# Graph layer and mixture-of-experts on one core: the routing of the last tiles, the first expert slots and the weight loads of the overflow turns in another order

**Trace summary.** How to read it: one execution, slowest core, us unless ns; L and a number is a source line. 1 busy time by engine, 2 the same in 40 slices (tenths; PEclk the granted TensorE clock), 3 DMA queues, 4 the chain that set the end, 5 groups by cost and what they waited for, 6 DMA issues and landing times.

```text
span 414.7 us, 9689 instructions
## 1 busy us (share of the span) xinstructions
PE 371.4 (90%) x2942; PEld 360.5 (87%) x2942; DVE 289.6 (70%) x770; ACT 229.2 (55%) x519; POOL 114.9 (28%) x119
## 2 busy tenths in 40 slices
PE   0599899999999999599999999999999999989820
PEld 0477699999999988599999999999999999989820
DVE  5677868788888887768586666766666676576840
ACT  1233534535444557455686666766666677567840
POOL 4000000344354524332224333312233332312120
PEclk9999999999999999889999999999999999978985
DMA  8950055657575365175577685767658586675780
GB/s 263 362 188 0 23 200 210 214 208 236 195 255 180 140 218 166 55 228 131 113 174 229 148 190 123 194 153 175 147 132 194 122 216 177 118 228 179 220 259 16
DMA packets 37277, 72.36 MB, mean 174 GB/s; under 512 B 6144, under 2 KB 27008, under 8 KB 35200
## 3 DMA queue, kind: packets, MB, share of 16 engines
q1 hardware_dynamic: 30528, 63.55, 48.8%
q0 software_dynamic: 6720, 8.46, 11.2%
HBM read 56.12 MB, written 16.40 MB: 175 GB/s over the span
## 4 chain that ended last, share of the span: by engine, by line
PE 78%; DVE 7%; ACT 4%; issue 3%; DMA 3%; SPq 1%; POOL 0%; DVEq 0%; ACTq 0%; POOLq 0%
PE bank L1029 32%; PE both L1166 7%; PE both L1063 7%; PE both L1168 7%; PE both L1167 7%; PE both L1065 7%; PE both L1064 7%; DMA y_c<-ws_t 2%; PE bank L1108 2%; DVE split L911 2%; PE bank L1082 1%; DMA zg<-rows 1%; DVE split L713 1%; PE bank L1074 1%; ACT split L556 1%
## 5 line engine op out<-in xcount | busy, mean ns | idle before, releaser
L456 POOL DMA_INDIRECT out<-y_c,kept x36 | 59.3, 1648 | 101.9 <-issue 82.6
L1166 PE MATMUL both<-split,h_hi 128*128 128x256 f32 x288 | 84.5, 293 | 1.0 <-DVE h_lo L939 1.0
L575 ACT ACTIVATE h_raw<-bank,b_sb 128x256 f32<-128x256 f32 (+1 forms) x160 | 66.9, 462 | 29.1 <-PE bank L1029 27.8
L1168 PE MATMUL both<-split,h_lo 128*128 128x256 f32 x288 | 82.1, 285 | 0.0
L1167 PE MATMUL both<-split,h_hi 128*128 128x256 f32 x288 | 82.0, 285 | 0.0
L430 POOL DMA_INDIRECT rows<-zr,slot_i x32 | 45.2, 1413 | 122.8 <-DVE slot_i L780 117.9
L1063 PE MATMUL both<-split 128*128 128x258 f32 x256 | 76.2, 298 | 1.4 <-DVE self_sb L706 1.4
L1065 PE MATMUL both<-split 128*128 128x258 f32 x256 | 72.2, 282 | 0.0
L1064 PE MATMUL both<-split 128*128 128x256 f32 x256 | 72.0, 281 | 0.0
L1029 PE MATMUL bank<-zt,split 128*128 128x256 f32 (+1 forms) x480 | 63.8, 297 | 6.2 <-DVE zt L916 4.0
L1029 PEld LDWEIGHTS bank<-zt,split 128*128 128x128 f32 x480 | 62.6, 205 | 6.7 <-DVE zt L916 4.1
(11 more groups left out here) (154 smaller groups left out, 524.4 us busy)
## 6 DMA issues: line engine op xcount, KB each, us to landing
w_raw<-w SPq DMA_DIRECT2D x56, 512.0 KB, 5.2
adj_raw<-adj_t SPq DMA_DIRECT2D x16, 1024.0 KB, 5.0
rows<-zeros SPq DMA_DIRECT2D x10, 520.0 KB, 4.7
zg<-rows SPq DMA_DIRECT2D x18, 260.0 KB, 4.0
x_sb<-x SPq DMA_DIRECT2D x4, 512.0 KB, 5.4
out<-x SPq DMA_DIRECT2D x16, 128.0 KB, 1.7
b_sb<-b SPq DMA_DIRECT2D x13, 128.0 KB, 3.5
out<-y_c,kept POOLq DMA_INDIRECT x36, 4.1
```

The costliest lines, as they stand in the source:

```text
L456: pool.indirect_dma_start(out, Rows(kept[:, b, j:j + 1], 0), y_c[:, b, j, :], None, bounds_check=N - 1, oob_is_err=False, compute_op=ALU.a ...
L575: act.activation(h_raw[:, q % 2, c * SLOT:c * SLOT + n], source, ACT.Relu, bias=bias).then_inc(hid_relu, 1)
L1166: pe.matmul(o, h_hi[:, c, t], w_hi[:, d], start=(c == 0), stop=False, skip_group_check=True)
L1168: last = pe.matmul(o, h_lo[:, c, t], w_hi[:, d], start=False, stop=(c == FC - 1), skip_group_check=True)
```

**Old kernel.**

| | before |
|---|---|
| time, median of 3 | 416.05 us (415.94 to 416.46) |
| profiled execution, its own time | 416.46 us |
| span of the trace | 414.7 us |
| busy: PE / DVE / ACT / POOL | 371.4 / 289.6 / 229.2 / 114.9 us |
| moved by DMA | 72.36 MB, mean 174 GB/s |
| weight chunk loads, 512 KB each | 56, median 5.2 us from issue to landing |
| PE busy tenths, 40 slices of 10.4 us | 0599899999999999599999999999999999989820 |
| granted TensorE clock, tenths | 9999999999999999889999999999999999978985 |

**Reference program.**

```python
def gnn(h, adj, W_neigh, b_neigh, W_self, b_self):
    adj_norm = adj / (jnp.sum(adj, axis=1, keepdims=True) + 1e-05)
    return relu((adj_norm @ h) @ W_neigh.T + b_neigh + h @ W_self.T + b_self)

def ffn(x, Wg, bg, W1, b1, W2, b2):          # x: (1, 2048, 256)
    probs = softmax(xt @ Wg + bg)            # 8 experts
    top_p, top_i = top_k(probs, 2)
    top_p = top_p / top_p.sum(axis=-1, keepdims=True)
    combine = zeros((T, 8)).at[arange(T)[:, None], top_i].add(top_p)
    h = relu(einsum('td,edf->etf', xt, W1) + b1[:, None, :])
    y = einsum('etf,efd->etd', h, W2) + b2[:, None, :]
    return einsum('te,etd->td', combine, y)

x = x + gnn(layernorm(x), adj, ...)
x = x + ffn(layernorm(x), ...)
```

**Modification.**

- `SEEN` goes from 11 to 10 tiles, and the transposition of slot 0's rows within the last tile comes two of its sixteen steps earlier.
- TensorE makes the ranks of the last two tiles earlier among the second-layer products of slot 0.
- ScalarE takes the third and fourth `relu` of slot 0 and the high part of expert 1's chunk 1 ahead of the routing tails, and slot 0's exponential last.
- VectorE makes the low part of slot 1's rows before `counts`, not behind it.
- VectorE makes the low part of a fourth chunk behind `biased`, not before it.
- The loads of a unit's turn are those of the next unit, not of the one after it; the set that was loaded ahead of the turns for unit 1 is loaded in unit 0's turn. 52 chunks are loaded in place of 56.

```diff
@@ -41,7 +41,7 @@
     MAIN = 2 * SLOT
     FIXED = E * (MAIN // SLOT)
     EARLY = 2
-    SEEN = T - 5
+    SEEN = T - 6
     FIRST_SLOTS = [(h, e) for h in range(MAIN // SLOT) for e in range(EARLY)]
     MORE = (N + SLOT - MAIN) // P
     OVER = max(min(e * MORE, (TOPK * N + EARLY * SLOT - e * MAIN + e * (P - 1)) // P) for e in range(1, E + 1))
@@ -349,39 +349,42 @@
                     load_biases((e + 1) % 2, e + 1 if e + 1 < E else expert(0))
                     for f in [e + 1] if e + 1 < E else range(EARLY):
                         fill_after(f)
-                    coming = e + 2 if e + 2 < E else expert(e + 2 - E)
-                    load_weights(0, e + 2, coming)
+                    coming = e + 2 if e + 2 < E else expert(0) if e + 2 == E else None
+                    if coming is not None:
+                        load_weights(0, e + 2, coming)
                     sp.wait_ge(fill_out, 16 * (e if e + 1 < E else E))
                     rows_free(2 * e)
                     if e + 1 < E:
                         main_rows(2 * e + 2)
                     else:
                         load_rows(0, first_row(0))
-                    load_weights(1, e + 2, coming)
-                    load_weights(2, e + 2, coming)
+                    for c in (1, 2):
+                        if coming is not None:
+                            load_weights(c, e + 2, coming)
                     rows_free(2 * e + 1)
                     if e + 1 < E:
                         main_rows(2 * e + 3)
                     else:
                         load_rows(1, first_row(1))
-                    load_weights(3, e + 2, coming)
+                    if coming is not None:
+                        load_weights(3, e + 2, coming)
                 with sp.Fori(0, TURNS) as k:
                     with sp.If(k < turns):
                         for b in range(2):
                             u = 2 * k + b
+                            coming = expert(u + 1)
+                            load_weights(0, u + E + 1, coming)
                             hold(y_biased, u + FIXED)
-                            load_biases(1 - b, expert(u + 1))
-                            coming = expert(u + 2)
-                            load_weights(0, u + E + 2, coming)
+                            load_biases(1 - b, coming)
                             rows_free(u + FIXED)
                             load_rows(b, first_row(u + 2), P)
                             for c in range(1, 4):
-                                load_weights(c, u + E + 2, coming)
+                                load_weights(c, u + E + 1, coming)
                 hold(y_added[0], 32 * turns + 16 * FIXED)
                 hold(y_added[1], 16 * FIXED)
 
                 for c in range(4):
-                    hold(w_in[c], 32 * turns + 16 * (E + 2))
+                    hold(w_in[c], 32 * turns + 16 * (E + 1))
                 for b in range(2):
                     hold(b_in[b], 32 * turns + 16 * (E + 2 - 2 * b))
                     hold(row_in[b], 16 * turns + 8 * (FIXED + 2))
@@ -626,16 +629,16 @@
                 logits_in(T - 2)
                 relu(0, 1, 0, SLOT)
                 logits_in(T - 1)
+                relu(0, 2, 0, SLOT)
                 tail(T - 2, 2, T // RING - 1)
-                relu(0, 2, 0, SLOT)
                 relu(0, 3, 0, SLOT)
-                act.activation(warm[:, 1:2], ones[:, 0:1], ACT.Exp)
-                drop(0, 0, 1, SLOT)
+                high_w(1, 1, 2)
                 tail(T - 1, 3, T // RING - 1)
-                high_w(1, 1, 2)
                 high_z(1, SLOT)
                 high_w(1, 2, 2)
                 high_w(1, 3, 2)
+                act.activation(warm[:, 1:2], ones[:, 0:1], ACT.Exp)
+                drop(0, 0, 1, SLOT)
                 slot(1, 1, 1, 1, 1, (), 0)
                 slot(2, 0, 0, 2, 1, (), 0)
                 slot(3, 1, 1, 2, 1, (0, 1, 2, 3), 3)
@@ -954,11 +957,13 @@
                     for q in range(NQ):
                         hidden(s, q, n)
                     low_z(s + 1, n)
-                    for c in chunks[1:]:
+                    for c in chunks[1:3]:
                         low_w(1 - v, c, w)
                     if isinstance(s, int) and s == 1:
                         units()
                     biased(s, v, n)
+                    for c in chunks[3:]:
+                        low_w(1 - v, c, w)
 
                 def pair(k):
 
@@ -993,8 +998,8 @@
                 placed(T - 1)
                 low_w(1, 0, 1)
                 low_w(1, 1, 1)
+                low_z(1, SLOT)
                 counts()
-                low_z(1, SLOT)
                 coefs(0, 0, iota_e[:, 0:1], SLOT)
                 low_w(1, 2, 1)
                 low_w(1, 3, 1)
@@ -1123,10 +1128,10 @@
                     if back >= 2:
                         logits(i - 2)
                     if first:
-                        aggregate(b, T // 2, 3 * T // 4)
+                        aggregate(b, T // 2, T // 2 + 2)
                         pe.wait_ge(zt_r_sb, T - 2)
                         transpose_slot(0, 0, 1)
-                        aggregate(b, 3 * T // 4, T - 2)
+                        aggregate(b, T // 2 + 2, T - 2)
                     else:
                         aggregate(b, T // 2, T - 2)
                     if back >= 3:
@@ -1186,11 +1191,12 @@
                 for c in range(FC):
                     if c == 1:
                         logits(T - 1)
-                    if c == 3:
+                    if c == 2:
                         ranks(T - 2, 0)
+                    if c == FC - 2:
+                        ranks(T - 1, 1)
                     last = second(0, c, 0, SLOT)
                 last.then_inc(y_ps, 1)
-                ranks(T - 1, 1)
                 pe.wait_ge(hot_used, T)
                 pe.matmul(bank[5][:, 0:E], others[:], mask[:, 1, :], start=False, stop=True,
                           skip_group_check=True).then_inc(rank_ps, 1)
```

**Predicted.** TensorE was taken to wait at the passage from tiles to slots, then be full until about 365 us, so gains should reach the end. 3.3 + 2 - 2.1 = 3.2 us faster gave 412.9 us, range 410.2 to 416.4.

**Outcome.** Slower: a run takes 1.6% more time than it did.

| | before | changed |
|---|---|---|
| time, median of 12 runs each on one chip | 416.29 us (412.47 to 420.36) | 421.93 us (420.45 to 423.7) |
| span of the profiled execution | 414.7 us | 419.9 us |
| ratio | | 1.016 (1.0132 to 1.0187) |
| moved by DMA | 72.36 MB | 70.26 MB |

What follows compares the result with a forecast made beforehand.

Steps and rivals of the forecast that it cites:

- The gain at the passage from tiles to slots: Where TensorE waits for slot 1's rows and the first rows from DRAM: earlier placing, low part, ranks and rows save 3.3 us.
- placing right behind the last hidden part: End of the last tile: ranks come earlier, so placing follows at once, taking 1.6 of 1.83 us away.
- `counts` behind the low part of slot 1: At the passage: slot 1's low part follows the two weight parts (172.11) instead of starting at 173.09, saving 0.98 us.
- earlier ranks and rows: Ranks of the tile before, and rows one tile earlier: perhaps 0.7 of the 0.9 us of waiting and of the placing.
- the charge of 0.7 us for each of three units: Units at the end: chunks 1 to 3 issued only when the unit's coefficients are made; costs 2.1 us in all.
- The strongest way to the other side: Units at the end: third chunk 2 us late each, four units cost 8 us, about 418.7 us; slower at all 0.15.
- The 2 us for `biased` ahead of a fourth low part: Passage between the two turns and the end: `biased` no longer stands behind a fourth low part, about 2 us gained.

**Why the prediction was wrong.**

I forecast 412.9 us, 3.2 us faster, with a range up to 416.4; measured were 421.93 us, 1.6% slower. **The main cause of the outcome is the new place of the weight loads in the units of 128 rows: chunks 1 to 3 of the next unit's weights are issued only behind the current unit's coefficients, land after ScalarE is ready for them, and hold up the next unit.** With the old place put back alone, the changed kernel took 409.41 us; with the new place put alone into the kernel before, the time rose to 430.03 us.

- **The gain at the passage from tiles to slots: right, and too small.** I counted 3.3 us: 1.6 for placing right behind the last hidden part, 0.98 for `counts` behind the low part of slot 1, 0.7 for earlier ranks and rows. The low part was done 3.49 us earlier, and the two traces divide that nearly as forecast: the last hidden part ended 0.65 us earlier, the gap of 1.83 us in front of the placing is gone, and so is the 0.98 us in front of the low part. This is read from the traces; the moves were not tried one by one. The 0.65 us came with the ranks of the tile before the last, whose placing started at 163.48 in place of 164.12 us. Rows one tile earlier gave nothing that shows: TensorE waited for them 0.9 us before and 1.5 us after. I left out that TensorE's long wait for the low part was followed by half the clock: slot 1's hidden layer took 8.50 us after 4.0 us of waiting and 5.97 us after 1.6. Of the 6.0 us won at 182 us, 5.2 were left at the last full slot; in the three other traces with the changed passage slot 1 began within 1 us of the changed kernel's.
- **The step that failed: the charge of 0.7 us for each of three units, 2.1 us, for the later loads.** Measured, the term is about 12.5 us (421.93 against 409.41 us with the old place of the loads). I set the time from the exponential (380.52 us) to the first use of chunk 1 (385.76), 5.2 us, against one landing of 5.2 us, as if the chunk were issued at the exponential. Between the two lie the four small VectorE steps of the coefficients, the queue's read of a row number from the table, and the rows' own issue: in the changed kernel the exponential starts at 378.81 and the chunk is issued at 381.63, 2.8 us that I had not counted (3.1 us ahead of unit 1). The landing took 4.8 and 5.4 us ahead of units 1 and 3. ScalarE then waited 2.5 and 3.0 us for chunk 1, and TensorE 3.7 and 4.1 us where it had waited 1.1: the whole lateness reached it.
- **The second part of the same step: what a wait costs behind it.** I priced the late chunk by its lateness. TensorE's granted clock fell to 0.50 after both long waits, and the two hidden layers behind took 10.5 us each, where 48 products of that shape take 5.6. In the kernel before, one of the two took 8.47 and the other 5.57. With filler work for TensorE that kept the clock at 1.00 through all units the time was 419.12 us, so with the chunks still late the clock gives back 2.8 us of the 12.5 that the loads cost. It is not the root: at full clock a unit still began only every 12.2 to 13.1 us, where the kernel that issues the same chunks ahead of the coefficients begins one every 9.4 to 10.1.
- **The strongest way to the other side named nearly the right mechanism.** It had the third of the later chunks 2 us late in every unit, holding up ScalarE's list, 8 us in all, and 418.7 us. It was the first of them, chunk 1, that came 2.5 to 3.0 us late, ahead of two of the four units; the other two chunks added waits of 0.3 to 0.5 us each. From the last full slot to the end the changed kernel took 10.4 us more than before, net of what the earlier `biased` gave. I gave all slower outcomes together 0.15, by pricing the mildest case as the likeliest while the slack in my own sum was zero.
- **The 2 us for `biased` ahead of a fourth low part: about right, from two pairs of traces.** Nothing else in the change but the loads touches the stretch from the last full slot to the end. With the old order of the loads in both, it is 64.0 us against 65.8 in the kernel before, and with the new order in both 76.2 against 79.7: 1.8 and 3.4 us less. No run moved `biased` alone, and in the first pair the slow stretches of TensorE lie in different units, so the size stays open.
- **Fewer bytes.** 2.1 MB less were moved and it bought nothing that shows: the four chunks saved were never read by a unit. The kernel that issues early, with 52 chunks, and the one with the old loads, with 56, cannot be told apart (407.87 and 409.41 us).

The Trainium skill, "DMA: Bandwidth & Descriptors", section "Rules for kernel authors", says to issue a transfer early, compute, and wait for it late. The traces agree: with all four chunks issued at the head of a unit's list, each then waiting only for its own buffer, the same loads in the same turns gave 407.87 us against 421.93. The page "TensorE: Matmul & The Clock Gate" of the Trainium skill, section "What's actually happening", says that the clock has two levels, 1.2 and 2.4 GHz, and nothing between. The trace agrees: stretches lying wholly in a slow phase read 0.50 and those outside one 1.00, and other values belong to stretches that hold a switch.

**What to carry to other kernels.**

When a load moves later in a queue's list, write down everything the queue waits for and does ahead of it, and add that to the landing time before comparing with the slack; here 2.8 us of waits and issues stood ahead of a transfer of about 5 us, with 5.2 us of slack. Let each prefetch wait only for its own buffer, and put it ahead of waits for results: a prefetch one step ahead then did as well as one two steps ahead. A change that joins several moves can hide a good one behind a bad one: without the move of the loads the rest of this change is 2.4% faster than the kernel before (interval 1.7 to 3.1%), not 1.6% slower.

**What the runs showed of the hardware that was not expected.**

- A wait of TensorE of 1.1 us was followed by a slow phase in one unit of the kernel before (8.47 us for 48 products) and not in another (5.57 us). In the kernel with the loads put back and in the one with early issue the units wait 1.1, 0.7 and 1.1 us, and only the last wait was followed by one (8.95 and 9.03 us). All six waits of 3.7 us or more were: those at the passage of the two kernels with the old order there (8.50 and 8.20 us), and those ahead of units 1 and 3 in the changed kernel (10.50 us each) and in the one with the new loads alone (10.50 and 10.00 us).
- A slower TensorE hid late transfers: behind the slow unit 1, unit 2 of the changed kernel found its weights ready, and with the clock kept at 1.00 ScalarE waited 2.2 us for the same unit's first chunk.
